# A decay mask from broadcast sums and eight VectorE operations in place of matmuls, with the last rows normalised on GpSimd

## The diff under test

The mask: the running sums of each head go negated to DRAM as f32; each unit loads eight of them broadcast to all partitions (512 KB). VectorE subtracts the partition's own sum and takes the maximum with zero, for 128 columns at a time; ScalarE takes exp(-x). The mask matmuls and their operands go. The ends: the 32 gate tiles of the second token tile are multiplied at product group 4, where half of them were at group 0; two weight loads go out later; the normalisation of row blocks 8 to 10 of the second matrix moves from ScalarE (loads on SyncE's queue) to GpSimd with its own queue; the hidden-row scaling (`rows_h`) goes ahead of the statistics; VectorE takes six of the eight slices that stay, where it took five. Parts of the step list are moved by a few steps.

```diff
-    t_unit = [t_first + 14 + (4.0 * NM - t_first - 66) / NU * u for u in range(NU)]
+    t_unit = [t_first + 17 + (4.0 * NM - t_first - 69) / NU * u for u in range(NU)]
-    steps += [(t_gate + 0.1 + 0.7 * ic, 1, ("gy", 0, ic)) for ic in range(0, 32, 2)]
-    steps += [(t_gate + 6.1 + 0.9 * ic, 1, ("gm", ic)) for ic in range(32)]
-    steps += [(t_gate + 22.7 + 0.7 * ic, 1, ("gy", 1, ic)) for ic in range(0, 32, 2)]
+    steps += [(t_gate + 0.1 + 0.35 * ic, 1, ("gy", 0, ic)) for ic in range(0, 32, 2)]
+    steps += [(t_gate + 6.1 + 0.6 * ic, 1, ("gm", ic)) for ic in range(32)]
+    steps += [(t_gate + 12.2 + 0.35 * ic, 1, ("gy", 1, ic)) for ic in range(0, 32, 2)]
-    gates_at[0] = list(range(32, 48))
-    gates_at[4] = list(range(48, 64))
+    gates_at[4] = list(range(32, 64))
-    return b in (0, 2, 4, 6, 7)
+    return b not in (2, 5)
...
# SyncE, per unit
-                e.dma_start(mv[u % 2][0:16, :], bass.AP(mv_sp, c * 147456 + g * 9216, [[73728, 2], [1024, 8], [1, 1024]])
-                            ).then_inc(d_mv[u % 2], 16)
-                e.dma_start(st[u % 2][16:32, :], bass.AP(st_sp, c * 16384 + g * 1024, [[8192, 2], [128, 8], [1, 128]])
-                            ).then_inc(d_mv[u % 2], 16)
+                e.dma_start(nl[u % 2], bass.AP(nl_sp, c * 8192 + g * 1024, [[0, 128], [1, 1024]])).then_inc(
+                    d_nl[u % 2], 16)
...
# TensorE, per unit
-                e.wait_ge(d_mv[u % 2], 32 * (u // 2 + 1))
-                for jb in range(2):
-                    if u > 0:
-                        e.wait_ge(VA.sem, VA.at(u - 1, f"min{jb}"))
-                    e.matmul((PSC, PSD)[jb][0:128, 0:512], st[u % 2], mv[u % 2][:, jb * 512:(jb + 1) * 512],
-                             start=True, stop=True).then_inc(PA.sem, 1)
...
# VectorE, per unit
-                for jb in range(2):
-                    e.wait_ge(PA.sem, PA.at(u, f"m{jb}"))
-                    if u > 0:
-                        e.wait_ge(AA.sem, AA.at(u - 1, f"e{jb}"))
-                    e.tensor_scalar(dm_w[jb], (PSC, PSD)[jb][:, 0:512], 0.0, None, ALU.min).then_inc(VA.sem, 1)
+                e.wait_ge(d_nl[u % 2], 16 * (u // 2 + 1))
+                for j in range(8):
+                    cl = e.tensor_scalar(nl[u % 2][:, j * 128:(j + 1) * 128], nl[u % 2][:, j * 128:(j + 1) * 128],
+                                         nlc[g % 2][:, c * 8 + j:c * 8 + j + 1], 0.0, ALU.subtract, ALU.max)
+                cl.then_inc(VA.sem, 1)
...
# ScalarE
+                e.wait_ge(VA.sem, VA.at(u, "clip"))
                 for jb in range(2):
-                    e.activation(m_w[jb], dm_w[jb], AF.Exp).then_inc(AA.sem, 1)
+                    e.activation(m_w[jb], nl[u % 2][:, jb * 512:(jb + 1) * 512], AF.Exp, scale=-1.0).then_inc(AA.sem, 1)
...
-        for k in range(2, 8):
+        for k in range(2, 6):
             load_w(e, k)
+            if G < 2:
+                load_w(e, 6 + G)
+            if M1 <= G + 1 < NG:
+                rows_h(G + 1)
...
# GpSimd, at its end
+        def load_late(j):
+            mat, c, b = late[j - NJ]
+            if j < NJ + 3:
+                e.wait_ge(d_lo[j % 3], 16 * lo_count(j - 3))
+            else:
+                e.wait_ge(d_po[j % 3], 16 * ((j - NJ) // 3))
+            g = G_of[mat, b, c]
+            e.wait_ge(d_rs[g % 4], 16 * spills(g % 4, g))
+            e.dma_start(lr[j % 3], rows(z_sp, DM, c * 128, 128, b * 512, 512)).then_inc(d_pl[j % 3], 16)
+
+        load_late(NJ)
+        load_late(NJ + 1)
+        for k, (mat, c, b) in enumerate(late):
+            j = NJ + k
+            if k + 2 < len(late):
+                load_late(j + 2)
+            n = mat * 16 + c
+            e.wait_ge(d_pl[j % 3], 16 * (k // 3 + 1))
+            e.wait_ge(v_nb, n + 1)
+            e.wait_ge(AS.sem, AS.at(n, "rstd"))
+            e.tensor_scalar(lr[j % 3], lr[j % 3], rstd[n], nmr[n], ALU.mult, ALU.add).then_inc(g_o, 1)
+            e.wait_ge(g_o, k + 1)
+            e.dma_start(rows(out_tm, DM, c * 128, 128, b * 512, 512), lr[j % 3]).then_inc(d_po[j % 3], 16)
```

More of the change, by code:

```diff
@@ L98, in build_mamba @@
     cst_in = din("cst_in", 128, 512)
-    mv_in = din("mv_in", 32, 1152)
     hbc_sp = dint("hbc_sp", CONV, L, BF16)
-    mv_sp = dint("mv_sp", NCH * 2 * 64, 1152, BF16)
-    st_sp = dint("st_sp", NCH * 2 * 64, 128, BF16)
-    tab_sp = dint("tab_sp", 4 * 128, 8 * GW, F32)
+    nl_sp = dint("nl_sp", NCH, 64 * 128, F32)
+    tab_sp = dint("tab_sp", 5 * 128, 8 * GW, F32)
     gate_sp = dint("gate_sp", II, L, BF16)
@@ L139, in build_mamba @@
     id128b = bfv(O_END, 128)
-    O_EB = O_END + 256
+    O_EB = O_C + 2560
     eb_rep = f32v(O_EB, 4)
-    gcol = [f32v(O_END + 272 + 4 * i, 1) for i in range(2)]
-    gcol2 = [f32v(O_END + 280 + 4 * i, 1) for i in range(2)]
-    epsc = f32v(O_END + 288, 1)
+    gcol = [f32v(O_EB + 16 + 4 * i, 1) for i in range(2)]
+    gcol2 = [f32v(O_EB + 24 + 4 * i, 1) for i in range(2)]
+    epsc = f32v(O_EB + 32, 1)
     cw_s = f32v(O_C + 2688, 192)
@@ L174, in heads_rep, with nl_rows @@
         return f32ap(byte, [[8, 8], [0, NCH], [1, 8]])
-    mv = [bfv(O_MV + 2048 * i, 1024) for i in range(2)]
-    st = [bfv(O_ST + 256 * i, 128) for i in range(2)]
-    mvz = bfv(O_HBC, 2048)
+    nl = [f32v(o, 1024) for o in (O_MV, O_DM)]
+    O_NLC = [O_ST, O_XT2 + 2816]
+    nlc = [f32v(o, GW) for o in O_NLC]
+    def nl_rows(k):
+        return f32v(O_HL + k % 2 * 2048, 512, 64 * (k // 2), 64)
     def tab_rep(q, c, g):
@@ L203, in build_mamba @@
     yxd = [f32v(O_YXD + 2048 * i, 512) for i in range(2)]
-    dm_w = [f32v(O_DM + 2048 * i, 512) for i in range(2)]
     m_w = [bfv(O_MW + 1024 * i, 512) for i in range(2)]
@@ L241, in build_mamba @@
     zm = bfv(O_PH + 57344, 2048)
-    O_SM = O_PH + 61440
+    O_SM = O_PH + 61504
     rstd = [f32v(O_SM + 4 * i, 1) for i in range(32)]
@@ L263, in build_mamba @@
     d_wdt, d_tst = sem("d_wdt"), sem("d_tst")
-    d_mvw, d_mvc = sem("d_mvw"), sem("d_mvc")
-    d_mv = [sem(f"d_mv{i}") for i in range(2)]
-    g_mv = sem("g_mv")
+    d_nlw = sem("d_nlw")
+    d_nl = [sem(f"d_nl{i}") for i in range(2)]
     d_wx = [sem(f"d_wx{i}") for i in range(3)]
@@ L286, in build_mamba @@
     d_ht = [sem(f"d_ht{i}") for i in range(2)]
-    d_zo = {key: sem("d_zo%d_%d" % key) for key in [(11, b) for b in range(6)] + [(12, 0), (12, 1)]}
+    d_zp = [sem(f"d_zp{i}") for i in range(4)]
+    d_zo = {(11, b): d_zp[b // 2] for b in range(6)}
+    d_zo.update({(12, b): d_zp[3] for b in range(2)})
     d_end = sem("d_end")
@@ L293, in build_mamba @@
     p_dt, a_dt = sem("p_dt"), sem("a_dt")
-    VB = Steps(sem("v_tab"), "x one dtp a L S d ca")
+    VB = Steps(sem("v_tab"), "x one dtp a L S d nl ca")
     AB = Steps(sem("a_tab"), "abs exp ln eL eS ed")
@@ L300, in build_mamba @@
     d_tr = [sem(f"d_tr{i}") for i in range(2)]
-    PA = Steps(sem("p_a"), "sc m0 m1")
-    VA = Steps(sem("v_a"), "min0 min1 scg scm0 scm1")
+    PA = Steps(sem("p_a"), "sc")
+    VA = Steps(sem("v_a"), "clip scg scm0 scm1")
     AA = Steps(sem("a_a"), "e0 e1")
@@ L309, in build_mamba @@
     v_seq = Seq(sem("v_seq"))
-    VS_free = sem("v_ones")
+    g_o = sem("g_o")
+    d_pl = [sem(f"d_pl{i}") for i in range(3)]
+    d_po = [sem(f"d_po{i}") for i in range(3)]
     a_gt, v_gt = sem("a_gt"), sem("v_gt")
@@ L391, in build_mamba @@
     steps += [(t_tab + 24, 1, ("tab", 0)), (t_first + 1, 1, ("hb", 0)), (t_first + 1.1, 1, ("hb", 1))]
-    steps += [(t_first + 6 + k, 1, ("conv", k)) for k in range(6)]
-    steps += [(t_first + 7.3 + k, 1, ("tr", k)) for k in range(5)]
-    steps += [(t_tab - 2, 1, ("mvz",)), (t_tab + 23.5, 1, ("mvw",)), (t_tab + 26.5, 1, ("mv", 0)), (t_tab + 26.6, 1, ("mv", 1))]
+    steps += [(t_first + 9 + k, 1, ("conv", k)) for k in range(6)]
+    steps += [(t_first + 10.3 + k, 1, ("tr", k)) for k in range(5)]
+    steps += [(t_tab + 23.5, 1, ("mvw",)), (t_tab + 26.5, 1, ("mv", 0)), (t_tab + 26.6, 1, ("mv", 1))]
     for u, t in enumerate(t_unit):
@@ L468, in build_mamba @@
         if p is None:
-            w_at[2 + (k - 8) if k < 11 else last_use[NB - 7]].append(k)
+            w_at[5 + (k - 8) if k < 11 else last_use[NB - 7]].append(k)
         elif first_use[n] <= last_use[p // 4] + 2:
@@ L476, in build_mamba @@
     now_at = {G: [] for G in range(NG)}
-    loaded = []
+    loaded, late = [], []
     G, room = 0, 0.0
@@ L484, in build_mamba @@
                 continue
+            if (mat, c // 8) == (1, 1):
+                late += [(mat, c, b) for b in range(8)]
+                continue
             for b in range(8):
@@ L489, in build_mamba @@
                 loaded.append((mat, c, b))
-                room += 0.8 if (mat, c // 8) != (1, 1) else 0.4
+                room += 0.8
                 if room >= 1.0:
@@ L494, in build_mamba @@
     NJ0 = 128
+    NJ = len(loaded)
     done_at = {j: G for G in jobs_at for j in jobs_at[G]}
@@ L540, in zfree @@
         if c >= 12 and b >= 6:
-            e.wait_ge(d_zo[(11, 2 * (c - 12) + b - 6) if c < 15 else (12, b - 6)], 16)
```

(66 more changed lines are left out.)

## What the kernel has to compute

```
# x: (8, 2048, 4096) f32; H=64 heads of P=64, N=128, G=8 groups, K=4
proj  = x @ in_proj_w.T                       # gate 4096 | hbc 6144 | dt 64
xBC   = silu(causal_conv4(hbc)); x_, Bm, Cm = split(xBC)
dt_p  = softplus(dt + dt_bias); A = -exp(A_log)
state = state * exp(dt_p*A) + dt_p*x_ (outer) B      # scan over 2048 steps
y     = state . C + D*x_
yn    = rmsnorm_by_group(y) * norm_weight * silu(gate)
x     = layernorm(x + yn @ out_proj_w.T)
top1  = argmax(x @ gate_w.T + bias)                  # 4 experts, LoRA rank 8
x     = layernorm(x + x @ W_up.T + lora_delta(x, top1))
```

## The kernel as it stood

| | |
|---|---|
| times of three runs | 4306.22, 4308.05, 5139.47 us |
| profiled execution, its own time | 4308.4 us |
| its span | 4306.8 us on core 5 (4289.6 to 4306.8 over the cores) |
| busy | PE 98%, DVE 44%, ACT 34%, POOL 22% |
| chain that ended last | PE 94%, DMA 3% |
| 350 to 1300 us | PE busy 950.0 of 950, DVE 616.5, ACT 492.3, POOL 413.7, DMA share 0.75 |
| 2440 to 2500 us | PE busy 30.9 of 60, DMA share 0.93 |
| 4250 to 4307 us | PE busy 22.0 of 57, DMA share 0.89 |
| VectorE, minimum on 512 columns (L1127) | 256 of them, 686 ns each |
| GpSimd, 512 columns of f32 | 610 ns (a cast, L1307) to 1263 ns (an add, L1345) |
| issue of a DMA by GpSimd | 0.55 us (L1285) |
| store of 256 KB (r_sp<-AR), issue to landing | 2.9 us in the median |

### Profiler output for the unedited kernel

One profiled execution on the slowest core, in us unless ns is written; L12 is line 12 of the kernel. 1 busy time (PEld: TensorE's weight loads), 2 busy tenths in 40 slices (PEclk: granted clock), 3 DMA queues, 4 the chain that ended last, 5 costly groups with the idle time before them and its releaser, 6 DMA issues.

```text
span 4306.8 us, 67454 instructions; the slowest of 8 cores (4289.6 to 4306.8 us)
## 1 busy us (share of the span) xinstructions
PE 4203.0 (98%) x21312; PEld 1941.8 (45%) x21312; DVE 1885.8 (44%) x3278; ACT 1450.7 (34%) x2483; POOL 965.3 (22%) x1179
## 2 busy tenths in 40 slices
PE   6999999999999999999999799999999999999996
PEld 3444444444444444444444344444444444444443
DVE  0256666666666666666663243322212211221122
ACT  0035555555555555555553021111110222122213
POOL 1024444444444444444444100000000000000000
PEclk9999999999999999999999999999999999999998
DMA  9767777767777686777745876768785888567757
GB/s 164 162 110 128 120 123 122 124 121 125 122 125 123 119 129 117 126 126 117 126 93 114 202 210 187 203 193 225 213 215 171 218 211 217 161 222 220 225 175 230
DMA packets 546966, 692.67 MB, mean 161 GB/s; under 512 B 269432, under 2 KB 388856, under 8 KB 519992
## 3 DMA queue, kind: packets, MB, share of 16 engines
q1 hardware_dynamic: 442344, 292.57, 29.3%
q0 software_dynamic: 39904, 177.91, 28.7%
q10 hardware_dynamic: 64368, 217.87, 14.9%
HBM read 646.35 MB, written 223.87 MB: 202 GB/s over the span
## 4 chain that ended last, share of the span: by engine, by line
PE 94%; DMA 3%; SPq 1%; ACT 1%; DVE 0%; issue 0%; POOL 0%; ACTq 0%; another core or an unknown queue 0%; DVEq 0%; POOLq 0%
PE PS L745 50%; PE PS L842 39%; PE PS L790 1%; DMA AR<-xt 1%; SPq L548 1%; PE PS L804 1%; PE PS L811 1%; PE PS L798 1%; DMA out_tm<-AR 1%; PE PS L833 1%; DMA AR<-z_sp 1%; PE PS L755 0%; PE PS L866 0%; DMA AR<-wu_bf 0%; DMA hbc_sp<-AR 0%
## 5 line engine op out<-in xcount | busy, mean ns | idle before, releaser
L745 PE MATMUL PS<-AR 128*128 128x512 bf16 x10240 | 2256.1, 379 | 24.2 <-DMA AR<-xt 22.6
L842 PE MATMUL PS<-AR 128*128 128x512 bf16 x8192 | 1795.2, 380 | 30.6 <-DVE AR L1192 29.1
L745 PEld LDWEIGHTS PS<-AR 128*128 128x128 bf16 x10240 | 1001.7, 98 | 1218.2 <-issue 29.8
L842 PEld LDWEIGHTS PS<-AR 128*128 128x128 bf16 x8192 | 802.2, 98 | 1000.5 <-issue 44.2
L1192 DVE TENSOR_TENSOR AR<-PS,AR 128x512 f32<-128x512 f32 x256 | 177.0, 691 | 1276.3 <-PE PS L842 1236.6
L1112 DVE SCALAR_TENSOR_TENSOR AR<-AR 128x256 f32<-128x256 bf16 x1152 | 578.2, 510 | 172.2 <-ACT AR L888 88.9
L1050 DVE CAST AR<-PS 128x512 bf16<-128x512 f32 x320 | 219.5, 686 | 354.6 <-PE PS L745 354.0
L1345 POOL TENSOR_TENSOR AR<-AR 128x512 f32<-128x512 f32 x128 | 161.7, 1263 | 928.2 <-DVE AR L1155 928.2
L1368 POOL DMA_DIRECT2D AR<-loraB_st x16 | 7.9, 492 | 1593.7 <-PE PS L842 1593.7
L1127 DVE TENSOR_SCALAR AR<-PS 128x512 f32<-128x512 f32 x256 | 164.9, 686 | 305.0 <-PE PS L790 305.0
L975 ACT ACTIVATE AR<-AR 128x512 f32<-128x512 f32 x128 | 104.0, 814 | 541.6 <-DVE AR L1192 472.2
(11 more groups left out here) (98 smaller groups left out, 1968.6 us busy)
## 6 DMA issues: line engine op xcount, KB each, us to landing
AR<-win_t POOLq DMA_DIRECT2D x160, 512.0 KB, 8.3
AR<-wo_bf ACTq DMA_DIRECT2D x64, 1024.0 KB, 7.2
AR<-r_sp SPq DMA_DIRECT2D x256, 256.0 KB, 4.8
AR<-wu_bf ACTq DMA_DIRECT2D x64, 1024.0 KB, 7.0
wo_bf<-wout_t POOLq DMA_DIRECT2D x64, 512.0 KB, 9.2
wu_bf<-wup_t POOLq DMA_DIRECT2D x64, 512.0 KB, 9.2
AR<-xn SPq DMA_DIRECT2D x128, 256.0 KB, 4.5
r_sp<-AR ACTq DMA_DIRECT2D x128, 256.0 KB, 2.9
```

Source lines behind the costliest of these rows:

```text
L745: mm = e.matmul(ps[0:128, 0:TT], wcols(i, dc), xsl(it, dc), start=(dc == 0), stop=(dc == 31))
L842: mm = e.matmul(ps[0:128, 0:512], ych(c, dc), w[:, k * 512:(k + 1) * 512], start=(dc == 0 and mat == 0), stop=(dc == 31))
```

## Timing with the edit

Slower: a run takes 3.2% more time than it did.

The changed kernel takes 4446 us where the kernel before takes 4308: ratio 1.0317, 95% interval 1.0292 to 1.0342. Its profiled execution took 4446.68 us, with a span of 4445.1 us on core 6. Executions in which the cores of a die showed a lower granted clock (three of the five of the changed kernel, 4690 to 4924 us) are left out of every ratio here.

The account below looks back on a forecast made before the run. TensorE, busy 98%, sets the time: 55 and 29 us off, 84 in all, move its last matmul from 4272 to 4188, but GpSimd's late rows end at 4103 + 24 x 5.2 = 4228; predicted 4226 us, range 4193 to 4272.

Parts of the forecast that it names:

- VectorE is busy about 65%, eight operations of 128 columns should cost about the 1.4 us of the two that go: In the units: VectorE has room, and the eight new mask operations cost about 1.4 us, like the two removed.
- What replaces them isn't on the path: In the units: VectorE's new mask work delays nothing, and each unit's 512 KB of sums arrive 34 us ahead.
- 256 x 0.216 = 55 us: In the units: TensorE never idles, so removing 256 mask matmuls of 0.216 us each saves 55 us.
- The broadcast loads crowd the weight loads: In the units: TensorE loses 1 us each; with 7 us GpSimd rounds, about 4400 us; slower had chance 0.05.
- 29 us off at the turn to the output products: From projection to output products: TensorE's 29.1 us wait for the first residual add goes, saving 29 us.
- the cover that TensorE's products give to VectorE: At the start of the output products: 28 us of products cover the gate products moved four groups later.
- GpSimd, not TensorE, likely ends the kernel: In the tail: 24 late rows on GpSimd from 4103 us, 5.2 us each, end at 4228 us.
- The upper bound of 7 us for a round: In the tail: a GpSimd round of store, two issues and an operation takes 4.6 to 7 us, 5.2 likely.

Follow-up runs that it names:

- this part alone: Kernel before plus gate products at group 4, earlier yn transposes, and two weight loads after the first two residual adds; old mask and tail: ratio 0.9998.
- the kernel with all the ends: Kernel before, old mask kept, with gates at group 4, late weight loads, `rows_h` ahead of the statistics, and late rows on GpSimd: ratio 1.0084.

## Review

### Why the prediction was wrong

**The main cause.** The eight new VectorE operations of a unit read and write SBUF, and such an operation and a GpSimd instruction hold each other up. Alone one takes 275 ns; those that overlapped a GpSimd instruction (the issue of a DMA left aside) took 1382 ns in the mean and up to 5568. They cost 6.3 us a unit in place of the 1.4 us of the two that they replaced. With their result written to PSUM, where ScalarE then read it, and nothing else changed, each took 342 to 350 ns, the output products began 148 us earlier, and the kernel went from 1.0317 of the time before to 1.0003. In that kernel's profiled execution the output products begin 39 us earlier than before, they take 3 us longer, and the tail behind them is 25 us longer.

**"VectorE is busy about 65%, eight operations of 128 columns should cost about the 1.4 us of the two that go": the step that failed.** The count was not the trouble, nor the width: by themselves eight would take 8 x 195 ns, 1.6 us, as their starts lie 195 ns apart where GpSimd is silent; with GpSimd made to wait for them the eight took 1.8 us in the median unit. What failed was to price an operation by a row whose operand lay elsewhere: the two that went read PSUM, the eight read and write SBUF. The warning stood in the trace of before: there the masked scores' product (L1143), with two inputs in SBUF, took 427 ns in the median and 776 in the mean, up to 2824, and the minimum that reads PSUM (L1127) was flat at 678 to 693.

```profile
L1143 DVE TENSOR_TENSOR AR<-AR x256: 407/427/2824, 260.7 to 2321.9; 128x512 bf16<-128x512 bf16 x128
```

```profile
L1127 DVE TENSOR_SCALAR AR<-PS x256: 678/682/693, 257.9 to 2319.8; 128x512 f32<-128x512 f32 x128
```

The Trainium skill ("SBUF — State Buffer", section "Who interferes with whom") states that VectorE in a two-port mode, or with two SBUF inputs against a GpSimd instruction that reads SBUF, and GpSimd shut each other out for whole instructions, and that an operation with at most one SBUF input outside those modes does not contend. The traces agree on both sides: 267 to 5568 ns for the first kind, 681 to 691 ns for an addition with one input in PSUM, all of whose 128 instances ran beside GpSimd. The Trainium skill ("VectorE: DVE Perf Modes", section "What auto-detection actually checks") has one of the two-port modes, 2×_2P, taken only if a single source and the destination are in SBUF; that a destination in PSUM ended the contention agrees with it, and the single operation did get slower when alone, 345 against 275 ns.

**"What replaces them isn't on the path": failed with it.** At 65% VectorE had room; at 87% it had not. The scan's matmuls waited 92.8 us for masked scores and the projection 21.4 us for PSUM banks. Up to the first output product TensorE's idle time rose by 120 us, from 40 to 159, and its busy time fell by 11 us only, from 2385 to 2374, though 55 us of matmuls were gone. Of the 44 us between, 20 are the clock: the records show twelve stretches at half of full speed (1.2 GHz) between 385 and 2406 us, 41 us in all, each right behind a wait of 1.9 to 2.9 us for masked scores, where the kernel before had none. The other 24 us weren't itemised.

**"256 x 0.216 = 55 us" held in kind, not in full.** With the eight results in PSUM the output products began 39 us earlier than before. Of the other 16, 12 are idle time of TensorE that the kernel before didn't have, 6.2 in one wait for a projection weight and the rest among 8.6 of waits for GpSimd, and 3 are the cost of one stretch at half clock.

**"The broadcast loads crowd the weight loads", named as the strongest way to slower: not the cause.** Without them after the second unit the DMA share in the units fell from 0.74 to 0.59 and the kernel still took 4429 us. With them and the results in PSUM it took no longer than the kernel before.

**"29 us off at the turn to the output products": right on some cores, not on the slowest.** The wait for VectorE did go. With this part alone in the kernel the time didn't change (0.9998, 0.9950 to 1.0046), as the slowest core waited 14.6 us there for output weights. Four of its cores had no such wait and went through the output products in 1819 to 1831 us, where all cores of the kernel before took 1837 to 1847. With the tail's part added, it was five cores in 1817 to 1825 us, and three in 1850 to 1852 that waited 16 to 22 us for weights.

On the slowest core of the changed kernel the long wait, 10.6 us, was for one of the four weight loads that go out as the output products begin; the 1 MB loads of that stretch landed in 22.3 us in the median and in 11.0 before. The two loads that the new order hangs on the first two residual adds came late too, as those adds began only after 41 us of idle VectorE, released by the load of their input, which SyncE had queued behind transposes. They cost 0.6 us on this core and 11.3 us on one core of the kernel with all the ends. In its first 137 us of output products TensorE was busy for 118.9 us where it had been for 107.3 before, but 26 us of that ran at half clock, in two stretches, one begun inside the 10.6 us wait and one right behind 3.9 us of waits for gate products; before, 4 us were, and 15 at 0.81 of full clock. The prediction counted the cover that TensorE's products give to VectorE, and neither the landing of the weights nor the clock behind the waits. What slowed the loads on some cores and not on others wasn't isolated.

**"GpSimd, not TensorE, likely ends the kernel": right, with the size too small.** The loop that normalises the late rows is what ended the kernel. Its rows, in the changed kernel (timeline of GpSimd):

```profile
4299.74 0.77 POOL L1370 TENSOR_SCALAR AR<-AR 128x512 f32<-128x512 f32 x1 [29.84 <-DVE AR L1170]
4301.10 0.61 POOL L1372 DMA_DIRECT2D out_tm<-AR  x1 [0.59 <-POOL AR L1370]
4304.57 0.54 POOL L1358 DMA_DIRECT2D AR<-z_sp  x1 [2.86 <-DMA out_tm<-AR]
...
4339.04 0.54 POOL L1358 DMA_DIRECT2D AR<-z_sp  x1 [8.02 <-DMA out_tm<-AR]
...
4437.53 0.77 POOL L1370 TENSOR_SCALAR AR<-AR 128x512 f32<-128x512 f32 x1
```

The round is (4437.53 - 4299.74) / 23 = 6.0 us where 5.2 was taken, so 24 rounds are 19 us more. The largest part is the wait for the store, 2.4 to 8.0 us, 3.8 in the mean of 21; some 0.6 us between an operation and the issue of its store had no term in the sum. The upper bound of 7 us for a round was low by its own terms too: 5.6, 1.1 and 1.3 make 8.0. The tail came out at 64 us against 35 before. With the mask left as it was, all the changes behind the units together cost 0.84% (0.60 to 1.09%).

### What to carry to other kernels

Before an operation is moved to VectorE, look where its operands lie and what GpSimd does at that time: price it by a row with the same kinds of operand, and read minimum, median and maximum of that row, since a wide spread may be the mark of another engine; here the row to look at had a maximum of 6.6 times its median. If GpSimd is busy, try one side of a single-input operation in PSUM; putting GpSimd behind it in time gave only half of the loss back here, as GpSimd then met the next operation that reads SBUF twice. With three buffers and loads issued two rounds ahead, a load has to wait for the store issued just before it, and each round costs a store's whole landing. And where eight cores run the same program, look at every core before a term is called failed: a gain can be there on most of them and be hidden by the slowest. The mask with its results in PSUM and the old tail was not run; from the spans, 4295.4 less 25 us, an estimate is 4270 us.

### What the runs showed of the hardware

A blocked VectorE operation can stay blocked across several GpSimd instructions that follow each other at once: 26 operations that take 275 ns alone lasted 4.4 to 4.6 us across four of 1.04 us. It isn't always so: 84 others ended 80 to 107 ns behind the first of two such instructions, with the second already under way in the records, and took 1.08 us in the median. What decides between the two wasn't isolated. GpSimd paid little for it: its additions of bf16 tiles kept 1.04 us in the median and 1.29 at most. A 128-column operation to PSUM takes 345 ns and follows its predecessor after 253 ns (2.12 us for eight), against 275 and 195 ns within SBUF: some 30% dearer alone, three times cheaper in these units, 2.1 us against 6.3.
